# Four scores per key tile: the last one is issued behind the products with the values, and the heads go 0, 1, 3, 2

**Profiler page.** One profiled execution on the slowest core, in us unless ns is written; L12 is line 12 of the kernel. 1 busy time (PEld: TensorE's weight loads), 2 busy tenths in 40 slices (PEclk: granted clock), 3 DMA queues, 4 the chain that ended last, 5 costly groups with the idle time before them and its releaser, 6 DMA issues.

```text
span 820.5 us, 14610 instructions
## 1 busy us (share of the span) xinstructions
PE 764.5 (93%) x5059; PEld 232.1 (28%) x5061; DVE 658.5 (80%) x699; ACT 641.1 (78%) x1258; POOL 215.8 (26%) x339
## 2 busy tenths in 40 slices
PE   8389999999999999999999999999999999999976
PEld 4012222332222223332232223232232223222333
DVE  8588898789889888789889888789898988898012
ACT  4005988888888998888888988888888898888851
POOL 4100121333041422524031432524031302212121
PEclk9559999999999999999999999999999999999999
DMA  3760000055032000146132000135132000100000
GB/s 112 179 148 1 3 3 4 16 105 133 18 84 44 3 2 3 29 85 144 19 92 45 4 1 3 29 83 137 28 69 43 4 1 4 29 3 3 3 26 14
DMA packets 28681, 36.00 MB, mean 44 GB/s; under 512 B 7936, under 2 KB 16896, under 8 KB 28608
## 3 DMA queue, kind: packets, MB, share of 16 engines
q1 hardware_dynamic: 28608, 35.08, 18.8%
HBM read 18.94 MB, written 16.12 MB: 43 GB/s over the span
## 4 chain that ended last, share of the span: by engine, by line
PE 74%; DVE 10%; ACT 9%; issue 4%; DMA 1%; SPq 0%; POOL 0%; ACTq 0%; POOLq 0%; DVEq 0%
PE pv_bank L453 28%; PE score_bank L420 26%; ACT probs L694 8%; DVE neg_max L821 6%; PE score_bank L583 4%; PE score_bank L568 4%; PE row_bank L437 3%; PE score_bank L528 2%; PE score_bank L473 2%; PE score_bank L555 1%; PE score_bank L492 1%; PE score_bank L508 1%; PE score_bank L481 1%; PE pv_bank L534 1%; PE score_bank L493 1%
## 5 line engine op out<-in xcount | busy, mean ns | idle before, releaser
L821 DVE TENSOR_REDUCE neg_max<-row_bank 128x1 f32<-128x1024 f32 x512 | 612.6, 1220 | 106.0 <-PE row_bank L437 99.2
L694 ACT ACTIVATE probs<-score_bank 128x512 f32<-128x512 f32 x1024 | 542.4, 600 | 87.8 <-PE score_bank L420 81.5
L437 PE MATMUL row_bank<-k_op,q_op 51*128 51x512 bf16 x1024 | 329.0, 393 | 24.1 <-DMA k_op<-stacked_kb 13.3
L420 PE MATMUL score_bank<-q_op,k_op 54*128 54x512 bf16 x1024 | 313.1, 383 | 18.9 <-ACT probs L694 14.8
L453 PE MATMUL pv_bank<-probs,v_cur 128*32 128x512 f32 x2048 | 273.5, 606 | 0.1
L420 PEld LDWEIGHTS score_bank<-q_op,k_op 54*128 54x128 bf16 x1024 | 70.7, 93 | 330.2 <-ACT probs L694 273.0
L437 PEld LDWEIGHTS row_bank<-k_op,q_op 51*128 51x128 bf16 x1024 | 68.3, 94 | 79.0 <-DVE neg_max L821 62.4
L895 POOL CAST max_parts<-neg_max 128x16 bf16<-128x16 f32 x32 | 6.3, 196 | 248.2 <-DVE neg_max L821 248.2
L453 PEld LDWEIGHTS pv_bank<-probs,v_cur 128*32 128x32 f32 x2048 | 40.3, 108 | 79.5 <-issue 57.1
L659 ACT ACTIVATE max_row<-pv_bank 128x128 bf16<-128x128 f32 x32 | 8.9, 277 | 42.9 <-PE pv_bank L513 40.2
L936 POOL TENSOR_TENSOR pre_ln<-y_raw,x_b 128x128 f32<-128x128 f32 x28 | 12.9, 461 | 111.4 <-ACT y_raw L675 111.4
(11 more groups left out here) (114 smaller groups left out, 436.1 us busy)
## 6 DMA issues: line engine op xcount, KB each, us to landing
q_op<-stacked_q SPq DMA_DIRECT2D x32, 192.0 KB
k_op<-stacked_k SPq DMA_DIRECT2D x32, 192.0 KB
stacked_q<-q_parts SPq DMA_DIRECT2D x16, 192.0 KB, 3.2
stacked_k<-k_parts SPq DMA_DIRECT2D x16, 192.0 KB, 3.0
xT<-x_t SPq DMA_DIRECT2D x4, 512.0 KB, 4.2
stacked_q<-q_parts SPq DMA_DIRECT2D x16, 128.0 KB, 3.3
stacked_k<-k_parts SPq DMA_DIRECT2D x16, 128.0 KB, 3.0
resid_in<-x SPq DMA_DIRECT2D x8, 256.0 KB, 3.0
```

Source lines behind the costliest of these rows:

```text
L420: nc.tensor.matmul(bank[:], k_op[rows, 2 * g + pair, c * P:(c + 1) * P], q_op[rows, 2 * g + pair, qh * HALF:(qh + 1) * HALF], start=True, ...
L437: mm = nc.tensor.matmul(half_of(bank, kh), q_op[r:r + KB, 2 * g + pair, q0:q0 + P], half_of(k_op[r:r + KB, 2 * g + pair], kh), start=True, ...
L694: nc.scalar.activation(probs[:, c % PROBS_RING, hh, :], bank[:], ACT.Exp).then_inc(S["score_read"], 1)
L821: nc.vector.tensor_reduce(neg_max[:, unit % 2, hh, t:t + 1], bank[:], AX_X, ALU.max, negate=True).then_inc(S["row_read"], 1)
```

**Starting point.**

| what | value |
|---|---|
| median of 3 runs | 821.7 us (821.59 to 822.09) |
| the profiled execution's own time | 822.3 us |
| span of the profiled execution | 820.5 us |
| PE busy | 764.5 us (93%) |
| DVE busy | 658.5 us (80%) |
| ACT busy | 641.1 us (78%) |
| POOL busy | 215.8 us (26%) |
| mean granted PE clock | 0.976 of full speed |
| chain that ended last | PE 74%, DVE 10%, ACT 9%, issue 4%, DMA 1% |

**Computes.**

```python
q = split(x @ Wq.T + bq)
k = split(x @ Wk.T + bk)
v = split(x @ Wv.T + bv)
q_stp = q @ Wqs.T + bqs
cross_kv = jnp.cross(k @ Wks.T + bks, v @ Wvs.T + bvs, axis=-1)
scores = (jnp.einsum('bhqd,bhkd->bhqk', q, k) + jnp.einsum('bhqc,bhkc->bhqk', q_stp, cross_kv)) * temp
attn = jax.nn.softmax(scores, axis=-1)
out = jnp.einsum('bhqk,bhkd->bhqd', attn, v)
x = _layernorm(x + out.transpose(0, 2, 1, 3).reshape(Bx, Tx, Dx) @ Wo.T + bo)
h = jax.nn.relu(x @ W1 + b1)
x = _layernorm(x + h @ W2 + b2)
```

**Modification.** The two steps of a key tile become a burst of one order: the last score (head 2) of the tile before, then heads 0 and 1 of this tile, the jobs of the even step, head 3, and the products of the tile before. Row matmuls of two maxima are handed out over both steps, one after each score; the even step no longer issues what is left of them. The transposes for the normalisation (`norm_staged`), two to a step at steps 4 and 6, stand one to a step at 4, 6, 8 and 10, and the division moves from step 9 to 13. The ring sizes stay, and so does the amount of work.

```diff
@@ -90,9 +90,7 @@
 KB_ROWS = KB_AT + H
 LEAD = 24
 OPENING_STEPS = 10
-HEAD_PAIRS = ((0, 2), (1, 3))
-HEADS_ALONE = ((0, 1), (2, 3))
-LAST_HEAD = HEAD_PAIRS[-1][-1]
+EARLY_HEADS, LATE_HEAD, LAST_HEAD = (0, 1), 3, 2
 PARTS = 2 * TILES
 KQ = TOK // 4
 PROBS_RING = 4
@@ -115,11 +113,11 @@
 
 def tail_jobs(half):
 
-    jobs = {(0, 0): [("resid", half)], (0, 9): [("divide", half)], (1, 0): [("oT", half)], (1, 4): [("wo_staged", half)],
+    jobs = {(0, 0): [("resid", half)], (0, 13): [("divide", half)], (1, 0): [("oT", half)], (1, 4): [("wo_staged", half)],
             (1, 6): [("wo_stats", half)], (1, 7): [("stats1", half)], (2, 0): [("x1T", half)],
             (3, 7): [("stats2", half)], (3, 13): [("store_out", half)]}
-    for pair, at in enumerate((4, 6)):
-        jobs[0, at] = [("norm_staged", (half, 2 * pair)), ("norm_staged", (half, 2 * pair + 1))]
+    for t, at in enumerate((4, 6, 8, 10)):
+        jobs[0, at] = [("norm_staged", (half, t))]
     for n, at in enumerate((2, 4, 6, 8)):
         jobs[2, at] = [("ffn1", (half, n))]
     for t, at in enumerate((0, 2, 4, 6)):
@@ -152,8 +150,9 @@
 
 
 
-    def __init__(self, exp=None, heads=(), maxima=(), pv=None, finished=None, jobs=()):
-        self.exp, self.heads, self.maxima, self.pv = exp, heads, list(maxima), pv
+    def __init__(self, scores=(), maxima=(), pv=None, finished=None, jobs=(), goes_on=False):
+        self.scores, self.maxima, self.pv, self.goes_on = list(scores), list(maxima), pv, goes_on
         self.finished, self.jobs = finished, list(jobs)
 
 
@@ -198,16 +197,21 @@
                 if u > GROUPS and s == 2:
                     jobs += [("load", u - GROUPS - 1), ("load_kb", u - GROUPS - 1), ("stage_v", u - GROUPS - 1)]
             n = u * PARTS + s
-            maxima = max_tiles(tiles_before(n, not tail_before), tiles_before(n + 1, not tail_before))
+            c, part = divmod(s, 2)
+            maxima = []
+            if not part:
+                maxima = max_tiles(tiles_before(n, not tail_before), tiles_before(n + 2, not tail_before))
             if not project_next:
                 maxima = [tile for tile in maxima if tile[0] < UNITS]
-            c, part = divmod(s, 2)
             any_before = tail_before or (u, c) != (0, 0)
             pv = divmod(u * TILES + c - 1, TILES) if part and any_before else None
-            with_maxima = maxima or any(step.maxima and step.exp == (u, c) for step in steps)
-            steps.append(Step((u, c), (HEAD_PAIRS if with_maxima else HEADS_ALONE)[part], maxima, pv, u - 1 if pv and c == 0 else None, jobs))
+            if part:
+                scores = [((u, c), LATE_HEAD)]
+            else:
+                scores = [(divmod(u * TILES + c - 1, TILES), LAST_HEAD)] * any_before + [((u, c), hh) for hh in EARLY_HEADS]
+            steps.append(Step(scores, maxima, pv, u - 1 if pv and c == 0 else None, jobs, goes_on=not part))
     if not project_next:
-        steps.append(Step(pv=(UNITS - 1, TILES - 1), finished=UNITS - 1))
+        steps.append(Step([((UNITS - 1, TILES - 1), LAST_HEAD)], pv=(UNITS - 1, TILES - 1), finished=UNITS - 1))
     return steps
 
 
@@ -234,8 +238,8 @@
         self.total = dict.fromkeys(NAMES, 0)
         self.number = {}
         for n, step in enumerate(steps):
-            for hh in step.heads:
-                self._count("score", ("exp", step.exp, hh))
+            for tile, hh in step.scores:
+                self._count("score", ("exp", tile, hh))
             for tile in step.maxima:
                 self._count("row", ("max", tile))
             if step.pv:
@@ -414,7 +418,7 @@
                 def scores(u, c, hh):
 
                     r, pair = head_rows(hh)
-                    qh, g = divmod(u, GROUPS)
+                    qh, g = divmod(u % UNITS, GROUPS)
                     bank = score_slot(("exp", (u, c), hh))
                     rows = slice(r, r + KS)
                     nc.tensor.matmul(bank[:], k_op[rows, 2 * g + pair, c * P:(c + 1) * P],
@@ -584,19 +588,20 @@
                                                   start=(c == 0), stop=(c == FC - 1))
                         mm.then_inc(S["score_filled"], 1)
 
+                rows = iter(())
                 for step in seg.steps:
-                    rows = max_pass(step.maxima)
-                    if step.exp:
-                        u, c = step.exp
-                        if c == 0 and LAST_HEAD not in step.heads:
+                    if step.maxima:
+                        rows = max_pass(step.maxima)
+                    for (u, c), hh in step.scores:
+                        if c == 0 and hh == EARLY_HEADS[0]:
 
                             key = ("max_rows", u)
                             wait(pe, shift_loaded[u % 2], seg.after(f"shift{u % 2}", key))
-                        for hh in step.heads:
-                            scores(u, c, hh)
-                            next(rows, None)
-                    for _ in rows:
-                        pass
+                        scores(u, c, hh)
+                        next(rows, None)
+                    if not step.goes_on:
+                        for _ in rows:
+                            pass
                     if step.pv:
                         values(*step.pv)
                     for kind, i in step.jobs:
@@ -685,14 +690,13 @@
                                              bias=col("b1", i[1])).then_inc(S["score_read"], 1)
 
                 for step in seg.steps:
-                    if step.exp:
-                        u, c = step.exp
-                        wait(act, S["pv_done"], seg.product(TILES * u + c - PROBS_RING))
-                        for hh in step.heads:
-                            bank = filled(("exp", (u, c), hh))
-                            nc.scalar.activation(probs[:, c % PROBS_RING, hh, :], bank[:],
-                                                 ACT.Exp).then_inc(S["score_read"], 1)
+                    for (u, c), hh in step.scores:
+                        if hh == EARLY_HEADS[0]:
+                            wait(act, S["pv_done"], seg.product(TILES * u + c - PROBS_RING))
+                        bank = filled(("exp", (u, c), hh))
+                        nc.scalar.activation(probs[:, c % PROBS_RING, hh, :], bank[:],
+                                             ACT.Exp).then_inc(S["score_read"], 1)
                     if step.finished is not None:
 
                         wait(act, S["pv_done"], seg.after("pv", step.pv))
```

**Outcome.** The edit cost 5.8% of the run time.

The changed kernel takes 870.1 us (868.75 to 870.39) against 821.64 us of the kernel before beside it: a ratio of 1.0575, 95% interval 1.0555 to 1.0596. It is slower by 48.5 us, outside the forecast range. The two profiled spans are 868.6 and 820.5 us, 48.1 us apart.

A forecast was written before the change was run, and what follows sets the result against it. PE was taken to bound the kernel wherever a key tile carries a job. Long jobs added 37.6 us, short transposes and normalisation 3.5 us; with part of the waits taken as hidden, the forecast was 860 us, range 846 to 868 us.

The forecast's parts named there:

- Where the job must wait: In job tiles, the job awaits the exponential of its burst's first score; the tile takes 3.54 us, 0.38 us longer.
- The term of the long jobs: 99 long jobs in even steps, each tile 0.38 us longer: 37.6 us.
- The short jobs and the normalisation: Some 17 short transposes at 0.1 us each, parted normalisation tiles at 0.25 us in each of 7 halves: 3.5 us.
- Part of the waits is hidden: Over the whole kernel, part of the added waits would not show, giving about 860 us.
- Tiles without a job gain nothing: Tiles without a job keep four scores, then the products, and their wait; no gain there.
- The way to the other side: Job finds its bank free, products follow closer, normalisation spreads over DVE-bound tiles: about 816 us; chance of faster 0.07.

**Why the prediction named the right cause and missed the size.**

**The main cause.** The kernel became slower, from 821.6 to 870.1 us, because three scores now stand ahead of a job where two stood, and scores and jobs share three banks. The job takes the bank of the first score of its own burst, so PE stands idle until ACT has taken that exponential: 0.29 us ahead of the job in most such tiles, where it had none before, and the tile grows from 3.13 or 3.16 us to 3.51 or 3.54. (A burst is the scores that PE issues right behind a group of products; a long job is one of projection, output projection or feed-forward.) With two scores ahead of the job (and one row bank filled in each step), the last score still behind the products, the kernel took 818.3 us, and the 99 tiles with a long job fell from a mean of 3.56 us to the 3.14 us of before. With all four scores and both row banks ahead of the job it took 889.7 us, so it isn't the row bank that was split around the job. With the last score put back ahead of the products, and three scores still ahead of the job, it took 879.4 us; the 9 us more than in the changed kernel have a cause of their own, told below. The loss follows the number of scores ahead of the job, and not the place of the last score.

The Trainium skill, in "Perfetto Trace Analysis", section "Optimization Strategy", says that the same gap repeating on the engine that should be saturated can mean that SBUF or PSUM has no room to allocate the next tile, by the number of buffers or the size of tiles. The trace agrees in the ring of three banks: the idle 0.29 us stands ahead of the job and is gone with one score fewer ahead of it. What a fourth bank would do wasn't tried.

**Where the job must wait: right.** The prediction took the fourth score of a tile without a job, which starts 1.13 us after the burst, as the measure for a job in fourth place, and made a job tile of 3.54 us from it. Measured are 3.51 to 3.54 us in most such tiles, against 3.13 to 3.16 before. That it fits so closely is partly luck, as two small differences cancel. A job of the output projection started 1.17 us after the burst and not 1.13: the first exponential came 0.05 us sooner than in the tile that served as the measure, but the job started 0.74 us after that exponential, where the fourth score had started 0.65 us after it. And the next score came 1.06 us after the job and not 1.09.

**The term of the long jobs: too small, 37.6 us forecast, 42.1 measured.** It took one tile for all 99. In 20 of them, each the second key tile of a unit, ACT must first copy the finished unit out of its bank, which it can only do once the products have ended, and that copy now stands ahead of the exponential for which the job waits. Most of these 20 went from 3.13 or 3.16 us to 3.71 or 3.74 (three to 3.68), about 0.20 us more than the others: 20 x 0.20 = 4.0 us, and 37.6 + 4.0 is within 0.5 us of what was measured. Before, that copy cost job tiles nothing, as no job waited for ACT. The timeline of the changed kernel shows the copy (L704) and a wait of 0.49 us:

```profile
304.03 0.39 PE L424 MATMUL score_bank<-q_op,k_op 54*128 54x512 bf16 x1
...
304.17 0.60 ACT L704 ACTIVATE attn<-pv_bank 128x512 f32<-128x512 f32 x1 [0.20 <-PE pv_bank L457]
...
304.66 1.57 ACT L698 ACTIVATE probs<-score_bank 128x512 f32<-128x512 f32 x3
...
305.39 1.10 PE L572 MATMUL score_bank<-x1T,wt 128*128 128x512 f32 x2 [0.49 <-ACT probs L698]
```

**The short jobs and the normalisation: too small, 3.5 us forecast, 7.5 measured.** The 17 tiles with a transpose or `kbias` cost 3.7 us where 0.1 us each was assumed. The 28 tiles that normalisation touches cost 3.8 us where 0.25 us in each of 7 halves was assumed, as a single one turned a tile of 2.45 us into one of 3.04. Both kinds meet the same wait: with two scores ahead of the job their sums were -0.8 and 0.0 us. Ahead of the transposes for the normalisation PE stood idle for 6.9 us in the whole run, against 0.9 us before. With the normalisation back in pairs alone the kernel took 867.4 us, 2.7 less.

**"Part of the waits is hidden": wrong.** The sum gave 821.7 + 37.6 + 3.5 = 862.8 us, and the prediction took 2.8 us off without a row for it. The waits show in full in the length of the tiles: those that carry jobs are 42.1 + 3.8 + 3.7 = 49.6 us longer, where the two terms of the sum had 41.1. The other 110 of the 254 tiles became 3.0 us shorter, for the reason below, so the 2.8 us taken off are about right in size, but by luck. What failed in the size is the two terms: 8.5 us too small together, they put the upper end of the range, 868 us, 2 us below the 870.1 measured.

**"Tiles without a job gain nothing": wrong, a small gain.** They went from 2.45 to 2.39 us, as the first exponential of a burst follows its score by 0.42 to 0.43 us and no longer by 0.48. In the kernel before, ACT's first exponential of a tile had a wait on the count of finished products ahead of it, a count reached long before; now the exponential of the late last score is first, without that wait. One such wait put ahead of it took the kernel from 870.1 to 880.3 us. With the last score put back ahead of the products it took 879.4 us. So the move of the last score brought about 9 us here, through a wait that left the head of the burst, and not through the distance from exponential to products.

**The way to the other side.** A free bank at the job and a time of about 816 us were put as the strongest rival. The exponential did come 0.06 us sooner, but with three scores ahead the bank isn't free and PE stands idle for 0.29 us. With two ahead it is free, and the time was 818.3 us.

**What to carry to other kernels.**

When matmul jobs share a ring of N banks with the main work, count what was issued since the last long wait: the job must not take the bank of something issued in its own burst, so at most N - 1 fills go ahead of it. Price a place in a ring from a tile in which something already stands in that place, and then look for the tiles in which the reading engine has other work first. Once another engine's reply is exposed in each tile, a twentieth of a microsecond ahead of that reply is paid in each tile as well.

**What the runs showed of the hardware that was not expected.**

A second wait on one ScalarE instruction isn't free where the reply is on the path, even if its count was reached long before. With a wait on the count of products ahead of the first exponential of a burst, beside the wait for its score, that exponential started 0.48 to 0.49 us after the first score's start, without it 0.42 to 0.43. The long job tiles grew from a mean of 3.56 to 3.62 us, and the kernel by 10.2 us.

The chain that ended last shows the same tile in the changed kernel and in the one with the added wait (start us, us, what):

```profile
413.88 0.33 PE score_bank L424
414.22 0.02 issue
414.24 0.61 ACT probs L698
```

```profile
413.88 0.33 PE score_bank L424
414.21 0.02 issue
414.24 0.02 ACTq L302
414.25 0.04 issue
414.30 0.61 ACT probs L698
```

L302 is the line of the helper that waits for a count, and ACTq is ACT's sequencer. With two waits ahead of it, the exponential has a semaphore instruction of its own in front. That instruction starts at 414.24 us, where the exponential itself starts in the changed kernel, and the exponential follows 0.06 us later. So the added instruction stands behind the arrival of the score, and not in the idle time ahead of it. The trace has 301 such instructions on ACT in the changed kernel and 553 with the added wait, 252 more in 256 tiles; the kernel before has 553 as well:

```profile
L302 ACTq EVENT_SEMAPHORE  x301: 17/17/17, 6.2 to 837.0; - x151
L302 ACTq EVENT_SEMAPHORE  x553: 17/17/17, 5.2 to 849.0; - x185
```

In the 20 long job tiles where the copy of the finished unit stands ahead, the exponential starts 0.63 us after the score with the added wait and without it.

The Trainium skill, in "Perfetto Trace Analysis", section "Per-instruction lifecycle: what the profiler-reported window actually captures", says that an ACT instruction's slice leaves out its time in the semaphore wait. The traces agree: the 0.06 us appears as a longer idle time before the exponential, and not as a longer exponential, whose mean is 600 ns without the added wait and 601 with it. The semaphore instruction takes 17 ns of it; what the rest goes to, the runs don't tell.
